# Summing the upper right quadrant of attention scores on ScalarE in the query layout

### Which function is being tuned?

```python
scores = jnp.einsum('bqhd,bkhd->bhqk', Q, K) / math.sqrt(HEAD_DIM)
alpha = jax.nn.softmax(scores, axis=-1)
causal = jnp.tril(jnp.ones((n, n), dtype=bool))
alpha = jnp.where(causal, alpha, jnp.zeros((), dtype=alpha.dtype))
Y = jnp.einsum('bhqk,bkhd->bqhd', alpha, V).reshape(b, n, d)
```

### Which lines change?

The bursts of keys 512 to 1,023 in the first half of the queries are upper triangle in one quadrant: in the list before, they are `(4..7, 0)`. They are left out of `BURSTS`, so a group has 12 bursts, 48 chunks and 24 pieces in place of 16, 64 and 32. For the query tiles 0 to 3 the exponentials of the upper 512 keys are taken from the first score matmul instead: ACT reads bank 1 with the row maximum as bias and its accumulator writes the row sum to `den_u`. `S_ORDER` puts these tiles in the even steps. ACT's instruction stands in the odd step that follows, after the chunks of that step, and TensorE's second score matmul of each even step waits for it (`s_up`). VectorE adds `den_u` to the denominator before the reciprocal. The lists of steps change with it: chunks at six per four steps, pieces at three per four steps.

```diff
@@ -102,6 +102,8 @@
         negmax = sb("negmax", [P, 2, QT])
         vone = sb("vone", [P, VW])
         rden = sb("rden", [P, QT, 4])
+        den_u = sb("den_u", [P, NSL, GH, QT // 2])
+        den_t = sb("den_t", [P, QT // 2, 4])
         mparts = sb("mparts", [P, 2, 3, QT], BF16)
         mres = sb("mres", [P, 2, QT])
         zero8 = sb("zero8", [P, QT])
@@ -204,6 +206,8 @@
         s_ld = [sem(f"s_ld{i}") for i in range(NSL)]
         s_S = sem("s_S")
         s_max = sem("s_max")
+        s_up = sem("s_up")
+        s_dt = sem("s_dt")
         s_sp = sem("s_sp")
         s_mtp = sem("s_mtp")
         s_mtc = sem("s_mtc")
@@ -283,11 +287,12 @@
         MR = 3 * QT
         assert SROWS == MROW and N == 1024 and NGR == 16 and QT == 8
 
-        S_ORDER = (0, 7, 6, 1, 2, 5, 4, 3)
-        BURSTS = tuple((i, hf) for hf in range(2) for i in range(QT))
+        HQ = QT // 2
+        S_ORDER = (0, 7, 1, 6, 2, 5, 3, 4)
+        BURSTS = tuple((i, 0) for i in range(HQ)) + tuple((i, 1) for i in range(QT))
         NBU = len(BURSTS)
         NCH = NBU * GH
-        LAG_M, LAG_E, LAG_B, LAG_P = 9, 10, 7, 2
+        LAG_M, LAG_E, LAG_B = 9, 10, 6
         NPC = 2
 
         def diagonal(b):
@@ -301,9 +306,12 @@
             return min(max((i + 1) * P - hf * 512, 0), 512)
 
         NDG = sum(diagonal(b) for b in range(NBU))
-        at_chunk = [U + LAG_B + U * c // NCH for c in range(NCH)]
+        CHUNKS_IN_4 = (0, 0, 1, 2, 2, 3)
+        PIECES_IN_4 = (4, 5, 7)
+        at_chunk = [U + LAG_B + 4 * (c // 6) + CHUNKS_IN_4[c % 6] for c in range(NCH)]
         at_mask = [at_chunk[GH * b + GH - 1] for b in range(NBU)]
-        at_piece = [at_mask[n // NPC] + LAG_P + n % NPC for n in range(NPC * NBU)]
+        at_piece = [U + LAG_B + 4 * (n // 3) + PIECES_IN_4[n % 3] for n in range(NPC * NBU)]
+        assert all(at_piece[NPC * b] >= at_mask[b] + 2 for b in range(NBU))
         ends = [max(b for b in range(NBU) if BURSTS[b][1] == hf) for hf in range(2)]
         at_poc = [at_piece[NPC * b + NPC - 1] + 1 for b in ends]
         at_turn = [x + 2 for x in at_poc]
@@ -357,13 +365,15 @@
                 pe.wait_ge(s_expB, NCH * (pp - back) + cc + 1)
                 return
 
-        PV0 = [at_piece[NPC * (b + 1 - QT)] for b in ends]
+        begins = [min(b for b in range(NBU) if BURSTS[b][1] == hf) for hf in range(2)]
+        pv0 = [at_piece[NPC * b] for b in begins]
+        M_BANK = (6, 7, 6, 6)
+        M_BEFORE_PV = (GH + 1, GH + 2)
+        M_AFTER_NORM = (2, 2, 1, 2)
         for hl, x in enumerate(at_m):
-            hf = hl in (1, 2)
-            assert all((x - y) % U < (PV0[hf] - y) % U for y in (at_norm[hf] + 1,))
-        assert [x // U for x in at_norm] == [1, 2] and [x // U for x in PV0] == [1, 1]
-        M_BANK = (6, 7, 7, 6)
-        M_BEFORE_PV = (GH + 1, GH + 3)
+            hf = M_BANK[hl] - 6
+            assert 0 < (x - at_norm[hf]) % U < (pv0[hf] - at_norm[hf]) % U
+            assert M_AFTER_NORM[hl] == (at_norm[hf] + (x - at_norm[hf]) % U) // U
         CRT, CRP = 5, 3
         NCONST = 26
 
@@ -718,6 +728,14 @@
                         act.wait_ge(s_ST, NCH * g + c + 1)
                         wait_pos(act, s_pv, NBU * g + b - NET + 1)
                         nc.scalar.activation(et_sb[b % NET][:, hl, :], bk(ebank(c)), ACT.Exp).then_inc(s_expB, 1)
+                    if live(p, 0) and k % 2 == 1:
+                        hl, i = k // QT, S_ORDER[(k - 1) % QT]
+                        assert i < HQ
+                        act.wait_ge(s_max, U * p + k)
+                        if k == 1:
+                            wait_pos(act, s_dt, p - 2)
+                        nc.scalar.activation(bk(1), bk(1), ACT.Exp, bias=negmax[:, hl % 2, i:i + 1],
+                                             accum_out=den_u[:, u, hl, i:i + 1]).then_inc(s_up, 1)
 
             groups(act, body)
 
@@ -819,49 +837,18 @@
             pe.wait_ge(s_res, 4 * NB * CPB)
             pe.wait_ge(s_ve, 2 * NB * CPB)
 
-            def body(p, u):
...
+            def chunk(p, u, c, back):
+                if not live(p, back):
+                    return
+                g, (b, hl) = p - back, divmod(c, GH)
+                v, (i, hf) = (u - back) % NSL, BURSTS[b]
+                if b == 0:
+                    pe.wait_ge(s_ex, GH * g + hl + 1)
+                free_bank(pe, p, c)
+                nc.tensor.matmul(bk(ebank(c)),
+                                 ks[v][0:MROW + MR, hl, i * P:(i + 1) * P],
+                                 qs[v][0:MROW + MR, hl, hf * 512:(hf + 1) * 512],
+                                 start=True, stop=True).then_inc(s_ST, 1)
 
             def pieces(p, u, k):
                 for n, back in due(at_piece, k):
@@ -891,6 +878,44 @@
                     if piece == NPC - 1:
                         ins.then_inc(s_pv, 1)
 
+            def body(p, u):
+                for k in range(U):
+                    for b, back in due(at_turn, k):
+                        if not live(p, back):
+                            continue
+                        pe.wait_ge(s_poc, 2 * (p - back) + b + 1)
+                        for t in range(4):
+                            ins = nc.tensor.transpose(bk(6 + b)[:, t * P:(t + 1) * P],
+                                                      po_sb[:, (4 * b + t) * P:(4 * b + t + 1) * P], ident[:, :])
+                        ins.then_inc(s_T4, 1)
+                    if live(p, 0):
+                        hl, i = k // QT, S_ORDER[k % QT]
+                        if k == 0:
+                            pe.wait_ge(s_ld[u], 16 * 2 * TERMS * ((p - u) // NSL + 1) if isinstance(p, int) else
+                                       (16 * 2 * TERMS // NSL) * (p + (NSL - u)))
+                        wait_pos(pe, s_max, U * p + k - 1)
+                        for hf in range(2):
+                            if hf == 1 and k % 2 == 0:
+                                wait_pos(pe, s_up, U // 2 * p + k // 2)
+                            ins = nc.tensor.matmul(bk(2 * (k % 2) + hf), qs[u][0:SROWS, hl, i * P:(i + 1) * P],
+                                                   ks[u][0:SROWS, hl, hf * 512:(hf + 1) * 512], start=True, stop=True)
+                        ins.then_inc(s_S, 1)
+                    for hl, back in due(at_m, k):
+                        if not live(p, back):
+                            continue
+                        h = GH * (p - back) + hl
+                        pe.wait_ge(s_sp, 4 * h + 4)
+                        past = p - M_AFTER_NORM[hl]
+                        wait_pos(pe, s_norm, 2 * past + M_BANK[hl] - 5 if not isinstance(p, int) or past >= 0 else 0)
+                        nc.tensor.matmul(bk(M_BANK[hl])[MROW:MROW + MR, 0:P],
+                                         mparts[:, hl % 2].rearrange("p s i -> p (s i)"), identb[:, :],
+                                         start=True, stop=True).then_inc(s_mtp, 1)
+                    todo = due(at_chunk, k)
+                    chunk(p, u, *todo[0])
+                    pieces(p, u, k)
+                    for c, back in todo[1:]:
+                        chunk(p, u, c, back)
+
             pe.wait_ge(s_poz, 1)
             pe.wait_ge(s_const, NCONST)
             groups(pe, body)
@@ -1091,11 +1116,17 @@
                     for b, back in due(at_norm, k):
                         if not live(p, back):
                             continue
-                        g = p - back
+                        g, v = p - back, (u - back) % NSL
                         o4 = bk(6 + b).rearrange("p (i h r) -> p i h r", i=4, h=GH)
                         sl = slice(4 * b, 4 * b + 4)
                         dve.wait_ge(s_T4, 2 * g + b + 1)
-                        nc.vector.reciprocal(rden[:, sl, :], o4[:, :, :, DH]).then_inc(s_rc, 1)
+                        if b == 0:
+                            dve.wait_ge(s_up, U // 2 * (g + 1))
+                            nc.vector.tensor_tensor(den_t[:, :, :], o4[:, :, :, DH],
+                                                    den_u[:, v].rearrange("p h i -> p i h"), ALU.add).then_inc(s_dt, 1)
+                            dve.wait_ge(s_dt, g + 1)
+                        nc.vector.reciprocal(rden[:, sl, :], den_t[:, :, :] if b == 0 else o4[:, :, :, DH])\
+                          .then_inc(s_rc, 1)
                         dve.wait_ge(s_rc, 2 * g + b + 1)
                         hh, bb = (GH * g) % H, (GH * g) // H
                         dst = yx[:, ds(bb * QT + 4 * b, 4), ds(hh * DH, GH * DH)]
```

### Where does the old version spend its time?

The page is one execution under the profiler, slowest core; times in us unless marked ns, Lnnn a source line. Parts: engine busy times, 40 slices in busy tenths (PEclk is TensorE's granted clock), DMA queues, the critical chain, the costliest instruction groups (busy, mean ns, idle before and its releaser), DMA issues. The chain is left out here.

```text
span 1826.4 us, 34760 instructions
## 1 busy us (share of the span) xinstructions
PE 1591.1 (87%) x10326; PEld 773.4 (42%) x10327; DVE 1021.1 (56%) x1782; ACT 811.1 (44%) x1457; POOL 540.3 (30%) x666
## 2 busy tenths in 40 slices
PE   5989999999999999999999444499999999999900
PEld 3541333333332333233332233366766776676600
DVE  5769777776776777677771676221111212111178
ACT  2322777776776777677778201122222222222200
POOL 5333434344333344333342266200000000000076
PEclk9986999999999999999999655799999999999955
DMA  3583112222211222201200742211011001101044
GB/s 117 176 180 109 24 13 36 36 36 37 36 19 19 36 36 36 37 15 22 36 1 1 267 162 86 78 35 33 30 34 34 32 32 34 34 29 34 26 135 144
DMA packets 80682, 105.99 MB, mean 58 GB/s; under 512 B 9392, under 2 KB 62128, under 8 KB 80560
## 3 DMA queue, kind: packets, MB, share of 16 engines
q1 hardware_dynamic: 74416, 87.59, 19.8%
q0 software_dynamic: 6144, 16.79, 2.9%
HBM read 68.82 MB, written 35.52 MB: 57 GB/s over the span
## 5 line engine op out<-in xcount | busy, mean ns | idle before, releaser
L1081 DVE TENSOR_REDUCE negmax<-ps 128x1 f32<-128x1024 f32 x512 | 623.6, 1223 | 181.2 <-PE ps L839 175.0
L720 ACT ACTIVATE wfc<-ps 128x512 f32<-128x512 f32 x1024 | 606.8, 597 | 226.8 <-PE ps L861 190.4
L861 PE MATMUL ps<-arena 120*128 120x512 bf16 x704 | 271.6, 390 | 0.9
L957 PE MATMUL ps<-wfc,yx 128*128 x568 | 257.5, 597 | 0.8 <-DVE yx L1263 0.6
L977 PE MATMUL ps<-arena,yx 128*128 x1136 | 257.1, 380 | 0.4 <-ACT yx L765 0.4
L839 PE MATMUL ps<-arena 96*128 96x512 bf16 x704 | 230.2, 411 | 18.5 <-issue 9.8
L660 POOL DMA_INDIRECT yx<-expert_out,pos x64 | 61.5, 961 | 597.7 <-DMA expert_out<-yx 578.5
L977 PEld LDWEIGHTS ps<-arena,yx 128*128 128x128 f32 x1136 | 211.0, 191 | 26.2 <-issue 1.1
L619 POOL TENSOR_TENSOR wfc<-wfc,causal 128x512 f32<-128x512 f32 x128 | 162.8, 1272 | 197.6 <-ACT wfc L720 184.4
L889 PE MATMUL ps<-wfc 128*17 128x256 f32 (+3 forms) x2816 | 188.2, 348 | 0.7 <-POOL wfc L619 0.7
L762 ACT ACTIVATE yx<-ps 128x512 f32<-128x512 f32 x142 | 84.8, 597 | 220.6 <-PE ps L957 220.6
(11 more groups left out here) (154 smaller groups left out, 1349.4 us busy)
## 6 DMA issues: line engine op xcount, KB each, us to landing
arena<-qk_parts SPq DMA_DIRECT2D x132, 128.0 KB, 5.6
qk_parts<-x SPq DMA_DIRECT2D x32, 384.0 KB, 2.6
yx<-expert_in SPq DMA_DIRECT2D x71, 128.0 KB, 2.0
expert_out<-yx SPq DMA_DIRECT2D x71, 128.0 KB, 1.7
wfc<-in_L_ffn_w_fc SPq DMA_DIRECT2D x16, 512.0 KB, 10.0
arena<-in_L_ffn_w_proj SPq DMA_DIRECT2D x8, 1024.0 KB, 12.5
wfc<-qk_parts SPq DMA_DIRECT2D x60, 128.0 KB, 5.7
yx<-in_L_attn_content SPq DMA_DIRECT2D x8, 512.0 KB, 3.9
```

What stands on the lines that cost most here:

```text
L720: nc.scalar.activation(et_sb[b % NET][:, hl, :], bk(ebank(c)), ACT.Exp).then_inc(s_expB, 1)
L861: nc.tensor.matmul(bk(ebank(c)), ks[v][0:MROW + MR, hl, i * P:(i + 1) * P], qs[v][0:MROW + MR, hl, hf * 512:(hf + 1) * 512], start=True, s ...
L957: ins = nc.tensor.matmul(bk(1 + hf), xsT[:, kc, :], wfc[:, ds(off + (kc * FF + hf * 512), 512)], start=(kc == 0), stop=(kc == KC - 1))
L1081: nc.vector.tensor_reduce(negmax[:, hl % 2, i:i + 1], ps[:, 2 * (k % 2):2 * (k % 2) + 2, :], AX.XY, ALU.max, negate=True).then_inc(s_max, 1)
```

### How long did it take before?

| | before |
|---|---|
| median of 3 runs | 1826.8 us (1826.8 to 1829.18) |
| profiled execution: its own time, span | 1828.38 us, 1826.4 us |
| TensorE matmul, busy | 1591.1 us (87%) |
| VectorE, busy | 1021.1 us (56%) |
| ACT, busy | 811.1 us (44%) |
| GpSimd, busy | 540.3 us (30%) |
| row maxima (L1081), 512 of them | 623.6 us busy, 1223 ns each |
| exponentials of chunks (L720), 1,024 of them | 606.8 us busy, 597 ns each |

### Did it help?

Slower: a run takes 3.7% more time than it did.

The changed kernel takes 1894.0 us (median of 8 runs, 1890.4 to 1900.4) against 1826.8 us before: a ratio of 1.037, 95% interval 1.035 to 1.038. It is 67 us slower although TensorE executes 1,280 fewer matmuls (9,046 against 10,326). The profiled execution took 1888.5 us, its span is 1886.5 us.

A forecast was written before the change was run, and what follows sets the result against it. TensorE was taken to set the 1.67 us step before, a wait loop with ACT after. About +40 us over some 237 pairs, +5 to 8 at the start and -12 at the end were given as about +40: 1867 us, range 1820 to 1905.

The forecast's parts named there:

- the mechanism that it named: Attention: TensorE's second score half waits for ACT's sum of the previous step's upper half, so ACT cannot run ahead.
- 8 us of TensorE's work per group go, but turn into waiting: Each group: 16 chunks and 8 pieces fewer save 8 of TensorE's 53 us, but the saving becomes waiting.
- before the chunks begin: Start of attention, ahead of the first chunks: the same loop costs another 5 to 8 us.
- the other steps with scores: Middle of attention: pairs of steps get longer, adding 40 us over some 237 pairs.
- behind the last scores: End of attention: about 20 fewer exponentials give 12 us back.
- the casts of 258 ns and their waits add 0.1 us per pair: Pairs of steps in attention: casts, 258 ns each, and the waits for them lengthen each pair by 0.1 us.
- A pair of steps takes about 3.5 us against 3.33 us: Middle of attention: loop of 3.2 to 3.3 us plus piece delays and casts, about 3.5 us against 3.33 before.
- the ring: Loop per two steps: score matmul, chunk, three exponentials, sum and its accumulator on TensorE and ACT, 3.2 to 3.3 us.
- three exponentials 1.8 us: ACT, per two steps: three chunk exponentials ahead of the sum take 1.8 us of the loop.
- The strongest way to the other side: Attention pairs take about 3.2 us and the kernel ends near 1795 us; chance of faster 0.16.
- hidden piece delays: Product piece between the first two chunks delays the second exponential about 0.2 us in every other pair, unless hidden.

### Why was the prediction right, and where its sum was off?

The prediction was 1867 us, within 1820 to 1905, and slower with a chance of 0.79. Measured were 1894.0 us against 1826.8 us. Direction and range held, and so did the mechanism that it named. The cost was forecast as 40 us and was 67 us, and that it came this near is in part luck: the loop was priced too high, and a wait that costs more than the loop added was not in the sum.

**The main cause, as measured.** The change takes about 8 us of matmuls from each of 16 groups but puts a new loop on the engines: on ACT the sum of the upper half stands behind the chunk exponential of its step, TensorE's second score half in the next even step may not start before the sum is done, and the next chunks, which ACT needs to go on, stand behind it on TensorE. With the sum moved to the front of its step on ACT, and the same instructions otherwise, the kernel took 1766.9 us, 127 us less than the changed kernel and 0.969 of the kernel before. With ACT doing as many exponentials on constant data and TensorE no longer waiting, it took 1763.2 us. So neither ACT's load nor the amount of work is at fault, but the order.

**"8 us of TensorE's work per group go, but turn into waiting"** held. TensorE was 99% busy from 200 to 950 us before and 85% after. With the sum at the front and the transposition of head 2's maxima two steps later the kernel took 1745.1 us, 82 us below the kernel before, so most of the removed work (8 us in each of 16 groups, 128 us by the prediction's prices) can be turned into time.

**The sum, part by part.** The stretches run from the first row maximum to the 33rd, where the second group begins, on to the last, the 512th, and on to the last division.

| | forecast | changed kernel | with head 2's transposition two steps later |
|---|---|---|---|
| before the chunks begin | +5 to 8 us | +6.5 us (44.7 against 38.2) | +6.4 us |
| the other steps with scores | +40 us | +62.7 us (863.8 against 801.1) | +21.0 us (822.1) |
| behind the last scores | -12 us | -10.6 us (46.2 against 56.8) | -10.6 us |

First and third line held. The forecast's own parts add up to 33 to 36 us, not to the 40 that it gave; it does not say why. The second line holds two errors that partly cancel.

**The step that failed: "the casts of 258 ns and their waits add 0.1 us per pair".** This term took the transposition of the maxima as it was before the change. But the change gave head 2's transposition another bank and renumbered the steps: it now shares its bank with the output of the group before and comes one step behind that group's division, which VectorE finishes only after a 1.22 us maximum, an addition, a reciprocal and a product. TensorE stood still for up to 1.87 us there, 26.3 us in 15 recorded places over the whole run. Moving that transposition two steps later alone gave 46 us back: 1847.8 in place of 1894.0 us. Without this wait the change would have cost 21 us, 1.1%, half of the forecast. The wait could have been worked out from the lists in the diff: a divided bank in step 24, its next use in step 25.

**"A pair of steps takes about 3.5 us against 3.33 us" was too high for the loop.** Over the steps of the second line a pair took 3.34 us before (801.1 us for 239.5 pairs), 3.43 us with the loop alone and 3.61 us in the changed kernel: the loop adds 0.09 us per pair, not 0.17. Two terms of the ring were near: the sum took 658 ns where 600 had been assumed, and the read of the accumulator, assumed at 0.1 to 0.2 us, added 0.10 us (1868.4 us without it against 1894.0; 1821.0 against 1847.8 with the later transposition). The term "three exponentials 1.8 us" was too large where they queue. In the kernel with the later transposition (the fourth line is the next round's sum):

```profile
543.55 0.66 ACT L737 ACTIVATE ps<-ps,negmax 128x512 f32<-128x512 f32 x1
...
544.38 0.39 PE L900 MATMUL ps<-arena 96*128 96x512 bf16 x1 [0.56 <-ACT ps L737]
...
545.02 1.68 ACT L730 ACTIVATE wfc<-ps 128x512 f32<-128x512 f32 x3 [0.70 <-PE ps L848]
...
546.60 0.66 ACT L737 ACTIVATE ps<-ps,negmax 128x512 f32<-128x512 f32 x1
```

From the first of the three exponentials to the sum pass 1.58 us, and the whole round takes 3.05 us. A record lasts 597 ns, but queued exponentials can start 0.49 us apart (two of them take 1.08 us in all). About 70 of 239 rounds took 3.0 us in this way, without idle time on ACT between the exponentials; in the others ACT waited for a chunk or did a cast between them, and most took 3.4 to 3.8 us.

**Why the wait costs more with the loop than without it.** With the sum first, the later transposition was worth only 22 us (1766.9 to 1745.1 us), with the loop 46. The granted clock fits the difference. In the changed kernel there are 12 waits of 1.8 to 1.9 us for the division, and at each the clock went to 0.50 (1.2 GHz) within 3 us; with the sum first there are 12 of nearly the same length (1.76 to 1.82 us), and it did so at 4. Taking them away raised the mean granted clock from 200 to 950 us from 0.96 to 0.99 with the loop, and left it at 0.98 without. An estimate from these means: 0.03 more over 750 us is about 45 us less at 0.50, worth at most about 22 us. No run holds the clock fixed, so this is not shown.

**The strongest way to the other side**, a sum of only 0.6 us and hidden piece delays, ending near 1795 us, did not come. Rounds of 3.0 us did occur, shorter than its 3.2 us, but in fewer than a third. What does bring the kernel below the one before is to take the loop off the path, by a place one exponential earlier.

### What carries over to other kernels?

When work moves to an engine that has slack on average, trace the ring of waits that the new instruction closes, in program order of every engine in it, and add it up; an engine at 70% busy says nothing about that. Place the instruction that others wait for as soon as its input is there, ahead of work whose result is not urgent: here this one move was worth 127 us of 1894. And when a schedule is renumbered, look again at each pair of events that share a buffer, since one step of distance can turn a free wait into a stall. When a ring is priced, take the distance from start to start of queued instructions and not the length of their records: here that was as little as 0.49 against 0.597 us.

### What did the runs show of the hardware that was not expected?

- The read of ACT's accumulator is an instruction of its own with a record of 203 ns, but it starts 0.09 us before the exponential's record ends and adds only 0.10 us: leaving it out 256 times gave 26 us in one pair of kernels and 27 us in another.
- Queued exponentials of 128 x 512 overlap in their records: 597 ns long, they can start 0.49 us apart (two in 1.08 us at 518.21 us of the changed kernel).
- An exponential of 128 x 512 took 597 ns from PSUM to SBUF, 658 ns in place in PSUM with bias and accumulator (659 ns with the bias alone), and 712 ns from SBUF to SBUF with both.
- TensorE's granted clock fell to 0.50 (1.2 GHz) at idle stretches of less than 2 us: at all 12 waits of 1.8 to 1.9 us in the changed kernel, but only at 4 of 12 of 1.76 to 1.82 us in the kernel with the sum first; there, 1.81 us of idle time before 547.81 us left the clock at 1.00. In the kernel before, TensorE has three idle stretches of 3.1 to 3.5 us in attention, and the clock fell at each.
